# Ring of three transposed rows, and the lower rows' patches moved from ScalarE to GpSimd, in an involution layer on one core

**Profiler page.** How to read it: one execution, slowest core, us unless ns; L and a number is a source line. 1 busy time by engine, 2 the same in 40 slices (tenths; PEclk the granted TensorE clock), 3 DMA queues, 4 the chain that set the end, 5 groups by cost and what they waited for, 6 DMA issues and landing times. The chain is left out here.

```text
span 3460.8 us, 94615 instructions
## 1 busy us (share of the span) xinstructions
PE 3091.5 (89%) x35984; PEld 2542.3 (73%) x35984; DVE 2396.7 (69%) x4274; ACT 1514.5 (44%) x2549; POOL 1766.4 (51%) x1051
## 2 busy tenths in 40 slices
PE   5999999999999999999993763699889978997998
PEld 4888888888888888888882542577777767776777
DVE  5777777777777777777666772566767676676766
ACT  2112121121211212112113653588878877886887
POOL 3656665556665665666651003255545545554553
PEclk9999999999999999999996776699999999998999
DMA  5002020020200201200007894133434343343332
GB/s 141 19 19 67 19 71 19 19 68 22 60 26 19 68 22 30 56 19 22 19 19 290 338 344 144 45 95 87 132 84 108 90 132 83 93 109 107 106 86 65
DMA packets 132094, 290.91 MB, mean 84 GB/s; under 512 B 28369, under 2 KB 64466, under 8 KB 130770
## 3 DMA queue, kind: packets, MB, share of 16 engines
q1 hardware_dynamic: 112338, 237.76, 24.3%
q10 hardware_dynamic: 18432, 33.56, 2.6%
q0 software_dynamic: 1152, 17.30, 1.2%
HBM read 202.82 MB, written 85.74 MB: 83 GB/s over the span
## 5 line engine op out<-in xcount | busy, mean ns | idle before, releaser
L469 DVE SCALAR_TENSOR_TENSOR prod<-filt,bf,xn 128x512 f32<-128x512 f32 x1024 | 760.6, 748 | 410.4 <-PE filt L531 402.7
L531 PE MATMUL filt<-x_hi,wf_hi 128*128 128x512 f32 x2304 | 908.5, 394 | 4.2 <-POOL x_lo L227 4.2
L531 PE MATMUL filt<-x_hi,wf_lo 128*128 128x512 f32 x2304 | 905.8, 393 | 0.4 <-issue 0.4
L531 PE MATMUL filt<-x_lo,wf_hi 128*128 128x512 f32 x2304 | 898.7, 390 | 0.0
L293 ACT ACTIVATE fu_hi<-fused 128x512 fp32r<-128x512 f32 x128 | 81.0, 632 | 1211.9 <-DVE fused L409 1211.9
L1365 PE MATMUL aps<-r_hi,w2u 128*126 128x352 f32 x1536 | 460.6, 364 | 126.9 <-DVE r_lo L1277 66.8
L245 POOL TENSOR_TENSOR sums<-prod 128x1024 f32<-128x1024 f32 x128 | 308.0, 2407 | 469.7 <-DVE prod L469 469.7
L531 PEld LDWEIGHTS filt<-x_hi,wf_lo 128*128 128x128 f32 x2304 | 433.3, 188 | 98.6
L531 PEld LDWEIGHTS filt<-x_lo,wf_hi 128*128 128x128 f32 x2304 | 433.4, 188 | 97.0
L531 PEld LDWEIGHTS filt<-x_hi,wf_hi 128*128 128x128 f32 x2304 | 433.8, 188 | 94.4 <-issue 5.2
L1218 ACT ACTIVATE cols<-aps,b2u,own 126x352 f32<-126x352 f32 x768 | 443.2, 669 | 109.1 <-DVE cols L1301 109.0
(11 more groups left out here) (139 smaller groups left out, 3674.9 us busy)
## 6 DMA issues: line engine op xcount, KB each, us to landing
xn<-x SPq DMA_DIRECT2D x32, 1024.0 KB, 12.1
y<-ybuf ACTq DMA_DIRECT2D x128, 256.0 KB, 2.0
ys<-y SPq DMA_DIRECT2D x32, 1024.0 KB, 9.8
xs<-x SPq DMA_DIRECT2D x32, 1024.0 KB, 15.6
r<-rb POOLq DMA_DIRECT2D x8, 2112.0 KB, 12.0
r_lo<-r SPq DMA_DIRECT2D x64, 264.0 KB, 5.0
out<-res SPq DMA_DIRECT2D x128, 120.0 KB
xq<-x SPq DMA_DIRECT2D x64, 168.0 KB, 3.2
```

The costliest lines, as they stand in the source:

```text
L469: dve.scalar_tensor_tensor(prod[:, t, k, :].rearrange("p (h w) -> p h w", w=W), filt[:, (t * K0 + k) % RING, :].rearrange("p (h w) -> p h ...
L531: last = pe.matmul(dst, w(t), v(t), start=(n == 0), stop=(n == len(terms) - 1))
```

**Old kernel.**

| | us |
|---|---|
| median of 3 runs (lowest to highest) | 3456.81 (3451.97 to 3456.83) |
| the profiled execution, its own time | 3462.61 |
| its span in the profile | 3460.8 |
| TensorE matmul busy | 3091.5 (89%) |
| VectorE busy | 2396.7 (69%) |
| GpSimd busy | 1766.4 (51%) |
| ScalarE busy | 1514.5 (44%) |

**Task.**

```python
# layer 1: x = x + involution(_gn(x))
r = relu(bn(einsum('bchw,oc->bohw', x, w1) + b1))        # 128 features
wm = einsum('bchw,oc->bohw', r, w2) + b2                 # 16 groups x 49 taps per pixel
wm = wm.reshape(b, G, 1, K * K, h, w)
xu = _unfold(x, 7).reshape(b, G, GC, K * K, h, w)        # 7x7 neighbourhoods
out = (wm * xu + eps).sum(axis=3)
```

**Modification.** The ring of transposed rows has three slots instead of four, so that the third row is no longer transposed ahead of the first product and `transposes(c + 2)` follows `products(c)`. The lower rows' patches of the first group are no longer written by ScalarE, ahead of the first unit and after the last copy of each other unit; GpSimd writes them, in four instructions and a gate, right after the second group's lower rows and before `begin`. A new semaphore, `xn_lower`, tells of both groups' lower rows.

```diff
@@ -931,7 +931,7 @@
         def sem(name):
             return ctx.enter_context(nc.semaphore(name))
 
-        RING_T = 4
+        RING_T = 3
         cols2 = sb("cols2", [PATCH, 2, BLK // 2, 2, BR, BC, 2])
         r_hi = sb("r_hi", [P, POS, 2, BLK], F32R)
         r_lo = sb("r_lo", [P, POS, 2, BLK], F32R)
@@ -972,7 +972,7 @@
         pads, masked = sem("pads"), sem("masked")
         r_hi_done, r_lo_done = sem("r_hi_done"), sem("r_lo_done")
         a_ready, a_dve, a_act = sem("a_ready"), sem("a_dve"), sem("a_act")
-        norm_here, xn_act, xn_pool, res_begun = sem("norm_here"), sem("xn_act"), sem("xn_pool"), sem("res_begun")
+        norm_here, xn_act, xn_lower, xn_pool, res_begun = sem("norm_here"), sem("xn_act"), sem("xn_lower"), sem("xn_pool"), sem("res_begun")
         wrapped, y_scaled = sem("wrapped"), sem("y_scaled")
         t_ready, t_copied = sem("t_ready"), sem("t_copied")
         c_ready, c_first, c_done = sem("c_ready"), sem("c_first"), sem("c_done")
@@ -1040,7 +1040,7 @@
                 def load_x(t, p, h):
                     u = t * PAIRS + p
 
-                    positive(sp, xn_act, 2 * (u - 1) + (h + 1))
+                    positive(sp, xn_act if h == 0 else xn_lower, 2 * (u - 1) + (h + 1))
                     positive(sp, xn_pool, 2 * (u - 1) + (h + 1))
                     positive(sp, res_begun, 2 * (u - 1) + (h + 1))
                     for q in range(QUARTERS):
@@ -1148,10 +1148,20 @@
                     for n, to, of in patch_pieces(1, h):
                         last = pool.tensor_scalar(to, of, abu[64:P, n, 0:1], abu[64:P, n, 1:2], ALU.mult, ALU.add)
                     last.then_inc(xn_pool, 1)
+                    if h == 1:
+
+                        pool.wait_ge(xn_pool, 2 * u + 2)
+                        pool.tensor_tensor(gate[0:64, :], gate[0:64, :], gate[0:64, :], ALU.mult)
+                        for n, to, of in patch_pieces(0, h):
+                            last = pool.tensor_scalar(to, of, abu[0:64, n, 0:1], abu[0:64, n, 1:2], ALU.mult, ALU.add)
+                        last.then_inc(xn_lower, 2)
 
                 def begin(u, h):
 
-                    pool.wait_ge(xn_pool, 2 * u + (h + 1))
+                    if h == 0:
+                        pool.wait_ge(xn_pool, 2 * u + 1)
+                    else:
+                        pool.wait_ge(xn_lower, 2 * u + 2)
 
                     positive(pool, stored[h], u * (16 * QUARTERS))
                     r0, r1 = ((0, BR * C_SPLIT), (BR * C_SPLIT, HROWS))[h]
@@ -1190,7 +1200,7 @@
                     n, to, of = pieces[piece]
                     last = act.activation(to, of, ACT.Identity, bias=abu[0:64, n, 1:2], scale=abu[0:64, n, 0:1])
                     if piece == len(pieces) - 1:
-                        last.then_inc(xn_act, 1)
+                        last.then_inc(xn_act, 2)
 
                 def split(t, k):
 
@@ -1228,9 +1238,6 @@
                             normalise(u + 1, 0, PATCH_AT.index(n))
                         if new_images(after):
                             split(after[0], n - 2)
-                    if after:
-                        for piece in range(4):
-                            normalise(u + 1, 1, piece)
                     if new_images(after):
                         for k in range(TG - 2, POS):
                             split(after[0], k)
@@ -1238,9 +1245,8 @@
                 act.sem_inc(t_copied, 2)
                 act.wait_ge(const_in, 64)
                 act.wait_ge(pads, 4)
-                for h in range(2):
-                    for piece in range(4):
-                        normalise(0, h, piece)
+                for piece in range(4):
+                    normalise(0, 0, piece)
                 for k in range(AHEAD):
                     split(0, k)
                 units(act, unit)
@@ -1252,6 +1258,7 @@
                     u = t * PAIRS + p
 
                     positive(dve, xn_act, 2 * u)
+                    positive(dve, xn_lower, 2 * u)
                     positive(dve, xn_pool, 2 * u)
                     dve.tensor_tensor(abu[:, :, :], ab[:, t, p, :].rearrange("p (o n) -> p o n", o=1).to_broadcast([P, 3, 2]),
                                       msk[:, :, :], ALU.mult)
@@ -1341,7 +1348,7 @@
 
                     if c == 0 or BR * (c - 1) + PR <= SPLIT < BR * c + PR:
 
-                        pe.wait_ge(xn_act, 2 * u + (1 if c == 0 else 2))
+                        pe.wait_ge(xn_act if c == 0 else xn_lower, 2 * u + (1 if c == 0 else 2))
                         pe.wait_ge(xn_pool, 2 * u + (1 if c == 0 else 2))
 
                     pe.wait_ge(wrapped, u * HB + (c + 1))
```

**Forecast.** TensorE was taken to set the pace in the steady units. From 3456.8 us, 7 for the start and 17 for the units were subtracted, giving 3433; the prediction was 3435 us, between 3412 and 3453.

**Outcome.** Faster: a run takes 0.73% less time than it did.

| | before | after |
|---|---|---|
| median, us | 3456.82 | 3431.58 |
| lowest to highest of 4 runs, us | 3451.97 to 3460.62 | 3427.63 to 3436.39 |
| profiled span, us | 3460.8 | 3428.6 |

The ratio is 0.9927, with a 95% interval of 0.9912 to 0.9943: 25.2 us faster, of a forecast of about 22.

What follows compares the result with a forecast made beforehand.

Steps and rivals of the forecast that it cites:

- the third row's wait: In each later unit, the first product fills the third transposes' 1.03 us wait for a copy, saving 0.5 us.
- 32 equal units: Over the layer's units, the saving of 0.5 us a unit was counted 32 times, about 17 us.
- gaps in the product phase: Unexplained gaps among TensorE's products, such as 1.77 us before the last ones, shift with the phase and do not shrink.
- The early start: At the layer's start, ScalarE's split no longer follows the lower patches; the first unit starts some 7 us earlier, once.
- GpSimd's added work costs nothing: GpSimd's extra patches, about 3.2 us a unit, vanish in its wait for the stores, 4.4 us each.
- ScalarE's four instructions at a unit's end: ScalarE's 3.08 us of patches at a unit's end lie where it idles anyway.
- The case against: Per unit, late copies delay last products 0.6 us or more, patches push loads: 1 us together, about 3480 us; slower: 0.10.

**Why the prediction was right, and which of its terms were off.**

The main cause of the gain is the order of work on TensorE. With the ring of three rows alone the kernel took 3433.69 us against 3457.32, 23.6 of the 25.2 us that the whole change brought. Moving the patches alone brought 5.3 us (3451.98 against 3457.32). The two add up to 28.9, a few us more than the whole, which lies within the runs' spread; on top of the ring, the patches brought 2.1 us by the medians (3433.69 to 3431.58).

By the traces, the ring alone shortened the layer by 24.1 us from its first memset to its last product. Some 11 of these are the third row's wait, 7.8 lie in the last units of the image pairs, 3.7 are TensorE's clock, which isn't shown to belong to the change, and 1.5 are in the start and the first units.

**The third row's wait: right in mechanism, sized a little too large.** The prediction said that the first product would start where the third transposes had waited for a copy, for 0.5 us a unit (unrounded 0.54, of which 32 make its 17 us). Measured: 36.78 us became 36.35 in the steady units, those in the middle of an image pair, so 0.43 us; TensorE stood 0.56 us for the last eviction instead of 1.03 us for a copy, and 1.03 - 0.56 is 0.47. With the patches moved and the ring left at four, the steady units stayed at 36.77 us.

**32 equal units: wrong, by a unit that was not typical.** The prediction multiplied 0.5 us by 32 and spoke of gaps in the product phase, such as 1.77 us ahead of the last products, that it could not explain. It had read the first unit of an image pair (it began at 2831.68 us), of which there are four. The steady units have no such gaps: their product phase lasted 18.1 us, and 23.8 in the unit that was read. That the gaps would not shrink in sum was right: the three first units that follow another pair took 131.5 us together before and 131.9 with the ring alone. But reading this unit hid two other kinds:

- The last units of an image pair gained more, 6.6 us in three, and 7.8 in three with the ring alone. In them a copy stands on ScalarE behind a split that waits over 3 us for a load, and TensorE now does a product ahead of that wait. VectorE's first sum of products then came 6.1 to 6.4 us sooner in the unit, and its last one 1.6 to 2.6 us sooner. Summed over the three units, TensorE's waits for VectorE fell from 11.3 to 6.3 us, those for ScalarE from 16.4 to 15.6. By these waits most of this gain comes through VectorE's earlier start, which the prediction didn't have.
- The second units of three pairs gained 5.1 us together, of which the third row explains 1.3. The rest is TensorE's clock. Before, the mean granted clock in 2875 to 2885 us was 0.83 of full speed; tap matmuls took 0.49 us there and 0.32 later, so a part ran at 1.2 GHz instead of 2.4. TensorE had stood 1.77 and 0.47 us with "issue" ahead of it. A drop costs 1.3 us. Of the 24 second units in six traces, seven had one, in four kernels. The long stand ahead of the last products may matter: it was 1.49 to 1.77 us in all eight units with a ring of four, and 0.93 to 1.30 us in 13 of the 16 with a ring of three. Drops followed six of the eleven stands of 1.49 us or more, and one of the 13 shorter ones. So the shorter ring may spare drops, but four in eight against three in 16 is too few to show it.

Ten us from the first taps of such a unit, in the kernel before (window, its length, TensorE busy, granted clock, share of the DMA engines, GB/s):

```profile
2875.00:2885.00 10.00, 9.58 (x45) 0.83 0.50 124
```

The same unit's first ten us in the kernel after, at the full clock:

```profile
2853.00:2863.00 10.00, 9.54 (x67) 1.00 0.48 116
```

**The early start: right, but over-sized.** The prediction took 7 us, because ScalarE's split no longer stands behind the lower patches. ScalarE's split did start 7.2 us sooner after the layer's first memset, and the first taps 8.5, but the first unit then took 3.5 us longer than before. With the first split held back to about its old place, the start cost 5.9 us by the trace; with the patches moved alone the median fell by 5.3. The step that failed is that nothing else stood in the way: VectorE's second half of the split, which reads two tensors, now meets GpSimd's add of the image's lower rows. One such split lasted 3.34 us beside that add, against 0.51 us alone, and 3.28 us when the add caught the first of them. Compared with the kernel that has the ring of three rows and nothing else, the first unit of the kernel after lost 3.7 us ahead of its first product, where these splits stand, and 1.1 us behind it, in gaps whose cause no run shows. An eviction by VectorE out of PSUM beside GpSimd's patches took 0.63 us, as elsewhere. The Trainium skill, GPSIMD Engine Reference, section 1 "Specifications", lists GpSimd's SBUF interfaces as shared with VectorE, with contention where a VectorE instruction has two SBUF inputs; these rows agree.

**GpSimd's added work costs nothing: right in the steady units, not in the first.** It was said to vanish in the wait for the stores, of 4.4 us by a mean over two waits a unit; the one behind the patches was 4.08 us in a steady unit and fell to 0.96. With the patches written twice, 3.4 us more a unit, the steady units stayed at 36.35 us and the kernel took 3433.84 us, against 3431.58. But with the first split held back, so that the first taps came as late as with the ring alone, the first unit took 84.0 us against 81.1; 1.5 us of that lie ahead of its first product, where splits by VectorE stand beside the longer work of GpSimd. ScalarE's four instructions at a unit's end were indeed off the path: moving them alone left the steady units at 36.77 us.

**The case against did not come.** It was that a late copy would delay the last products by 0.6 us or more. The copy came 0.34 us late, in place of 0.36 us that the same product had waited for VectorE's sums. Nor did the later patches push the next unit's loads far enough to matter, as the steady units show with the patches written twice.

The sum of the forecast was 24 us, as 17 in the units and 7 at the start. Measured alone they are 23.6 and 5.3. That the number came out close is in part luck: the third row's wait and the start were both taken too large, and the last units of the pairs, which were not in the sum, made up for it.

**What to carry to other kernels.**

A row that is prepared ahead by one step more than its consumers need can stand in front of work that is ready: when an engine waits inside its own order, look for an instruction behind the wait that needs nothing more, and put it ahead. Before multiplying by the number of units, list the length of every unit and see whether the one that was read is typical. When a product is put ahead of a wait, ask which other engine may then start sooner: here VectorE did. When an operation is made to start earlier, look at what else runs at that time: here VectorE's work with two SBUF inputs landed beside a GpSimd add and gained less than it was moved.

**What was not expected of the hardware.**

- A VectorE `tensor_tensor` on 128 x 352 with two SBUF inputs takes 0.51 us, and 3.28 to 3.34 us when it meets a GpSimd `tensor_tensor` of 3.0 to 3.2 us. It ends about 0.4 us behind that one (0.38 and 0.39 us). The same holds beside a GpSimd `tensor_scalar` of 1.42 us on 64 partitions: there the split took 1.50 us and ended 0.37 us behind it.
- TensorE's clock dropped at the start of some second units of an image pair, after a stand of TensorE of 1.7 to 2.2 us in two parts, and not after a like stand in another (1.50 and 0.47 us, at 2556.86 us before, clock 1.00). What decides it stays open.
- The part ahead of the involution varied by up to 6.6 us between profiled executions of kernels that don't differ there. The cause stays open.
